# An attention loop with its statistics taken one group later, two pairs of slots for the exponentials, and a rebuilt end

**Profile.** One profiled execution on the slowest core, in us unless ns is written; L12 is line 12 of the kernel. 1 busy time (PEld: TensorE's weight loads), 2 busy tenths in 40 slices (PEclk: granted clock), 3 DMA queues, 4 the chain that ended last, 5 costly groups with the idle time before them and its releaser, 6 DMA issues.

```text
span 975.0 us, 16673 instructions
## 1 busy us (share of the span) xinstructions
PE 635.8 (65%) x5953; PEld 445.9 (46%) x6037; DVE 670.6 (69%) x1893; ACT 430.7 (44%) x890; POOL 205.5 (21%) x165
## 2 busy tenths in 40 slices
PE   4948666666225269100007037999999999999998
PEld 4933222222111247000007037677765676777776
DVE  7576333333579894789997988465665777888775
ACT  2325223222287615543346132556554545454453
POOL 3000333333314450012210002677600000000000
PEclk9999877777755559655557565899999999999999
DMA  7000000000000100000004000000000000001000
GB/s 181 22 1 1 1 1 1 1 1 1 1 1 1 34 10 1 1 9 11 0 21 133 0 0 1 1 2 1 1 2 2 12 1 12 11 0 33 0 12 12
DMA packets 20748, 13.13 MB, mean 13 GB/s; under 512 B 1580, under 2 KB 19240, under 8 KB 20680
## 3 DMA queue, kind: packets, MB, share of 16 engines
q1 hardware_dynamic: 20680, 12.27, 4.6%
HBM read 9.12 MB, written 2.10 MB: 12 GB/s over the span
## 4 chain that ended last, share of the span: by engine, by line
PE 39%; DVE 27%; issue 4%; ACT 3%; POOL 1%; SPq 0%; DVEq 0%; DMA 0%; ACTq 0%; POOLq 0%
PE PS L1485 7%; PE PS L1500 6%; PE PS L1502 6%; PE PS L1501 6%; PE PS L1486 6%; DVE Bm L1069 5%; DVE rowm L1081 5%; PE PS L1484 4%; DVE A L1064 4%; DVE hmm L1006 2%; DVE hmm L1007 2%; DVE A L723 2%; DVE xn_w L723 1%; PE PS L1518 1%; ACT A L624 1%
## 5 line engine op out<-in xcount | busy, mean ns | idle before, releaser
L686 ACT ACTIVATE A<-PS,small_t 128x512 f32<-128x512 f32 x256 | 168.7, 688 | 125.7 <-PE PS L1486 124.2
L1500 PE MATMUL PS<-kT_w,A 128*128 128x128 bf16 x1024 | 174.9, 219 | 0.9 <-DVE A L1175 0.9
L1501 PE MATMUL PS<-kT_w,A 128*128 128x128 bf16 x1024 | 174.8, 219 | 0.0
L1502 PE MATMUL PS<-kT_w,A 128*128 128x128 bf16 x1024 | 174.8, 219 | 0.0
L1175 DVE TENSOR_TENSOR A<-A 128x512 bf16<-128x512 f32 x192 | 123.5, 689 | 12.0 <-ACT A L686 10.8
L1500 PEld LDWEIGHTS PS<-kT_w,A 128*128 128x128 bf16 x1024 | 100.2, 98 | 12.7 <-issue 4.8
L1501 PEld LDWEIGHTS PS<-kT_w,A 128*128 128x128 bf16 x1024 | 100.2, 98 | 6.5
L1437 PE MATMUL PS<-identf,slab 128*128 128x128 f32 x128 | 20.0, 309 | 125.2 <-ACT xn_w L653 121.8
L1485 PE MATMUL PS<-A,xn_w 128*128 128x512 bf16 (+1 forms) x256 | 98.5, 385 | 3.6 <-issue 0.4
L1502 PEld LDWEIGHTS PS<-kT_w,A 128*128 128x128 bf16 x1024 | 100.2, 98 | 0.0
L1486 PE MATMUL PS<-A,xn_w 128*128 128x512 bf16 (+1 forms) x256 | 98.3, 384 | 0.0
(11 more groups left out here) (286 smaller groups left out, 1347.9 us busy)
## 6 DMA issues: line engine op xcount, KB each, us to landing
slab<-in_L_ffn_w_dram SPq DMA_DIRECT2D x16, 256.0 KB, 3.1
xs<-in_x_dram SPq DMA_DIRECT2D x4, 512.0 KB, 5.9
cs<-in_ctx_dram SPq DMA_DIRECT2D x4, 512.0 KB, 6.6
out_dram<-xs SPq DMA_DIRECT2D x8, 256.0 KB, 2.3
A<-Bm SPq DMA_DIRECT2D x9, 64.0 KB, 2.0
xn_w<-in_L_ffn_W_dram SPq DMA_DIRECT2D x2, 256.0 KB, 2.7
A<-Bm SPq DMA_DIRECT2D x4, 36.0 KB, 1.9
A<-Bm SPq DMA_DIRECT2D x4, 24.0 KB, 1.8
```

The costliest lines, as they stand in the source:

```text
L686: act.activation(hf[:, e % 2, c, :], bank(c), ACT.Gelu_apprx_tanh, bias=b1).then_inc(S["h_gelu"], 1)
L1500: pe.matmul(o, hh[:, e % 2, c, t], w2h[:, e, c, :], start=(c == 0 and k == 0), stop=False, skip_group_check=True)
L1501: pe.matmul(o, hh[:, e % 2, c, t], w2l[:, e, c, :], start=False, stop=False, skip_group_check=True)
L1502: ins = pe.matmul(o, hl[:, e % 2, c, t], w2h[:, e, c, :], start=False, stop=(c == NC - 1), skip_group_check=True)
```

**Starting point.**

- median of 3 runs: 978.51 us (978.12 to 979.17)
- the profiled execution, its own time: 976.88 us
- its span in the trace: 975.0 us
- busy: PE, DVE, ACT, POOL: 65%, 69%, 44%, 21% of the span
- mean granted TensorE clock: 0.809 of full speed
- attention loop: from about 81 to 252 us
- from its end to the first rounded matmul: to about 281 us

**Reference program.**

```
x = x + tanh(g_xattn[0]) * L0_xattn(layernorm(x), ctx, ctx, ...)     # gated mLSTM attention, 8 heads of 16
x = x + tanh(g_ffn[0])   * L0_ffn(layernorm(x), ...)                 # both matmuls on int8-like rounded values
x = x + tanh(g_xattn[1]) * L1_xattn(ctx, layernorm(x))               # alignment by dynamic time warping
x = x + tanh(g_ffn[1])   * L1_ffn(layernorm(x), ...)                 # 8 experts, gates above a k-th value

# L0_xattn, for each batch and head
s_mat  = (q @ k.T) / sqrt(16) * exp(log_d - m)
denom  = maximum(abs(sum(s_mat)), exp(-m)) + 5e-5
h      = (s_mat @ v) / denom
h      = h * rsqrt(mean(h * h) + 1e-6) * (1 + outnorm_w)

# L0_ffn: the input is rounded with a scale from its global minimum and maximum
scale = max((max(x) - min(x)) / 255, 1e-8)
```

**Patch.**

`x_stats(m)` moves from batch 4(m + 2) to the end of batch 4(m + 2) + 3; `x_range(m, ...)` moves from batch 4(m + 2) + 1 to batches 4(m + 3) and 4(m + 3) + 1, one reduction each, and `divisors` from between the two products to behind both. `decay` gets a second pair of slots (in tile A, where nothing live lies then), so that an exponential waits for the product of two batches before, not of one before. GpSimd normalizes groups 0 to 5; groups 6 and 7 go to VectorE (`late_norm`), with both square roots on ScalarE (`roots`). The square of group 7 goes from VectorE to ScalarE. The sums of the layernorm over batches 0 to 15 and their scales stand right behind the loop, ahead of everything that groups 6 and 7 need.

```diff
@@ slots
-        decay = Bm[:, 8704:9728].rearrange("p (s c) -> p s c", s=2)
+        decay = [t.rearrange("p (s c) -> p s c", s=2) for t in (Bm[:, 8704:9728], A[:, 13312:14336])]
@@ GpSimd
-            for m in range(G4 - 1):
+            for m in range(G4 - 2):
@@ ScalarE
-                if b >= 1:
-                    act.wait_ge(S["prod_done"], 2 * b + half - 1)
-                act.activation(decay[:, half, :], bank(half), ACT.Exp).then_inc(S["exp_done"], 1)
+                if b >= 2:
+                    act.wait_ge(S["prod_done"], 2 * b + half - 3)
+                act.activation(decay[b % 2][:, half, :], bank(half), ACT.Exp).then_inc(S["exp_done"], 1)
...
+            def roots(m):
+                act.wait_ge(S["osum_done"], m + 1)
+                f = fin[:, 1, 32 * m:32 * m + 32]
+                act.activation(f, f, ACT.Sqrt).then_inc(S["osqrt_done"], 1)
+
+            roots(G4 - 2)
+            ln(1, (0,))
             keep(B - 2)
             keep_turned(B - 1)
             keep(B - 1)
-            act.wait_ge(S["osum_done"], G4)
-            f = fin[:, 1, 32 * (G4 - 1):32 * G4]
-            act.activation(f, f, ACT.Sqrt).then_inc(S["osqrt_done"], 1)
-
-            ln(1, (0,))
+            squares(G4 - 1)
+            roots(G4 - 1)
             act.wait_ge(S["shift_ready"], 1)
             for b in range(16):
-                if b == 2:
+                if b == 10:
                     ln(1, (1,))
@@ VectorE, in the loop over b (g = b // 4)
-                if b % 4 == 2 and g >= 1:
-                    divisors(g - 1)
-                if b % 4 == 0 and g >= 2:
-                    x_stats(g - 2)
                 weights_of(b, 1)
...
+                if b % 4 == 0 and g >= 3:
+                    x_range(g - 3, 0)
+                if b % 4 == 1 and g >= 3:
+                    x_range(g - 3, 1)
+                if b % 4 == 2 and g >= 1:
+                    divisors(g - 1)
                 if b % 4 == 3 and g >= 1:
                     mean_squares(g - 1)
-                if b % 4 == 1 and g >= 2:
-                    x_range(g - 2, 0)
-                    x_range(g - 2, 1)
+                if b % 4 == 3 and g >= 2:
+                    x_stats(g - 2)
@@ VectorE, behind the loop (new, whole; m = G4 - 1)
+            def late_norm(m):
+                t = osq[:, m % 2]
+                th = t.rearrange("p (m w) -> p m w", w=DH)
+                f = fin[:, 1, 32 * m:32 * m + 32]
+                dve.wait_ge(S["osqrt_done"], m - G4 + 3)
+                link(dve.reciprocal(f, f))
+                link(dve.tensor_tensor(th, heads(m)[:, :, 0:DH], last(f, DH), ALU.mult))
+                link(dve.tensor_tensor(four(t), four(t), rep(onw_b[:], 4), ALU.mult))
+                dve.tensor_tensor(g4(xs, m), g4(xs, m), four(t), ALU.add).then_inc(S["x2_ready"], 1)
             ln_stats(1, 0)
+            x_range(m - 2, 0)
+            x_range(m - 2, 1)
             ln_scales(1, 0)
...
+            late_norm(m - 1)
+            divisors(m)
+            x_stats(m - 1)
+            mean_squares(m)
+            x_range(m - 1, 0)
+            x_range(m - 1, 1)
+            late_norm(m)
+            x_stats(m)
+            link(x_range(m, 0))
             ln_stats(1, 1)
+            link(x_range(m, 1))
             ln_scales(1, 1)
```

More of the change, by code:

```diff
@@ L893, in weights_of @@
                 dve.tensor_tensor(smat[:, b % 2, half, :].rearrange("p (j c) -> p j c", j=2),
-                                  decay[:, half, :].rearrange("p (j c) -> p j c", j=2),
+                                  decay[b % 2][:, half, :].rearrange("p (j c) -> p j c", j=2),
                                   PS[:, 2 + 2 * half:4 + 2 * half, 0:256], ALU.mult).then_inc(S["prod_done"], 1)
@@ L944, in _ @@
                     ts(wqb, wtmp, MAGIC, None, ALU.subtract).then_inc(S["wq_ready"], 1)
+                if b % 4 == 0 and g >= 3:
[4 more added lines that the diff above has]
+                    divisors(g - 1)
                 if b % 4 == 3 and g >= 1:
                     mean_squares(g - 1)
-                if b % 4 == 1 and g >= 2:
-                    x_range(g - 2, 0)
-                    x_range(g - 2, 1)
-            m = G4 - 1
[L952 to L967, removed]
+                if b % 4 == 3 and g >= 2:
[9 more added lines that the diff above has]
+                dve.tensor_tensor(g4(xs, m), g4(xs, m), four(t), ALU.add).then_inc(S["x2_ready"], 1)
+            m = G4 - 1
             ln_stats(1, 0)
-            x_stats(m)
-            x_range(m, 0)
-            link(x_range(m, 1))
+            x_range(m - 2, 0)
+            x_range(m - 2, 1)
             ln_scales(1, 0)
```

**Effect.** The edit saved 7.4% of the run time.

The changed kernel takes 906.0 us (median of 4 runs, 905.18 to 906.73) against 978.78 (978.12 to 979.17) for the kernel before on the same chip: ratio 0.9257, interval 0.9241 to 0.9273. The profiled execution took 905.67 us, 71.2 less than the 976.88 of before; the sum had 68.1.

A forecast was written before the change was run, and what follows sets the result against it. Bound: VectorE's waits for GpSimd's `xs` in the attention loop, stalling TensorE and lowering its clock. Loop 63.9 plus end 4.2 gives 68.1 off 976.88, 908.8; plus 1.63 median offset, 910.4 us, range 907 to 918.

The forecast's parts named there:

- The loop: Attention loop: VectorE's six waits for GpSimd and the low clock behind them go, 3.26 us a batch, 63.9 us gained.
- The load of sums and statistics: VectorE in the loop: 1.8 us of moved work makes the first product 0.8 to 0.9 us late, covered; cost 0.
- The overload rival: Loop: 1.8 us of sums and statistics uncovered in six groups costs 10.7 us, 921; chance 0.06, mostly partial.
- GpSimd beside VectorE: Loop: products stay at 0.69 us beside GpSimd; divisors may stand up to 0.8 us, covered; cost 0.
- The slots: Second pair of slots for exponentials waiting for products: between 0 and 1.7 us gained, taken as 0.
- The end: Behind the loop to the first rounding: 3.5 us earlier at `mm_ready` plus 0.8 at ScalarE, 4.2 us taken.
- What follows isn't changed and only comes earlier.: Behind the end: rounding, first matmul and gelu keep their length; no gain or loss counted.
- The median against the profiled execution: Whole run: median of the runs lies 1.63 us above the profiled execution, added to 908.8 for 910.4.
- blocking: Rival in the loop: no product starts during GpSimd's 3.57 us, 15.4 us lost in six groups, 926; chance 0.04.
- no part of the old waits was left: Rival in the loop: `x2_ready` comes later than four batches, 1 us left in each group, 916; chance 0.03.
- the clock never fell in the loop: Rival: TensorE does not keep its clock without rests, loop loses 84.6 us, 995; chance 0.01.
- The second pair helps: Rival in the loop: TensorE's 0.22 us before its exponents is due to a slot, 6.6 us gained, 904; chance 0.04.

The follow-up runs named there:

- later_statistics_alone: Kernel before with only the new places of statistics, ranges and divisors in the loop, one slot pair, old end: 912.94 us against 978.92.
- two experiments: Kernel before with only the second pair of slots: 978.62 us; changed kernel with one pair of slots again: 907.47 us.
- with fillers: Kernel before with three one-column memsets added at the start of VectorE's queue: 977.85 us against 979.06.
- new_end_alone: Changed kernel with statistics, ranges and divisors of the loop back in their old places, two slot pairs and rebuilt end kept: 968.64 us, ratio 0.9895.
- changed_kept_warm: Changed kernel with idle matmuls on TensorE where it waits around the path products and before the second half of the transposed tokens: 907.08 us.

**Why the prediction was right, and where it was not.**

**The loop (63.9 forecast).** Right: 63.7. The six waits of the earlier trace rows are gone and the clock is 1.00 throughout. The chain is 3.2 us ahead of the statistics (3.3 forecast), and the pace of batches 2 to 7 in the earlier trace rows holds for all. `later_statistics_alone` shows it by itself: its loop falls by 63.4 us.

**The load of sums and statistics (0).** Right, and the cover that is left was put too small. Sums and statistics hold the queue for 1.6 us (134.17 to 135.77) and not 1.8, so the first product was 0.6 late and not 0.8 to 0.9, and the second was on time. A further reduction of 0.6 us cost only 0.3 us in the whole loop. The overload rival counted six groups; behind the sixth, in batch 31, no product follows, so only five could have paid.

**GpSimd beside VectorE (0).** Right in both halves. The products keep 0.69 us. The divisors, which read SBUF twice, take 1.00 us at 183.07 beside GpSimd's last addition and 0.20 at 192.92 without it, 0.8 as forecast. The Trainium skill, "GPSIMD Engine Reference", section 8, names operations with two SBUF inputs as those that contend with GpSimd, and the trace agrees.

**The slots (0).** Right, by two experiments. The 0.2 us of TensorE in each batch stays with either number of slots, so it is not a slot that it waits for.

**The end (4.2 forecast, 5.1 measured).** The mechanism held and the size was off. Up to `mm_ready` it gave 4.3 us (23.8 to 19.5) instead of 3.5. The sum had named two waits that go, and a third was not in it: VectorE's wait for the root of the layernorm, which the waits of the kernel before have and those of the changed kernel don't:

```profile
DVE lnt L740 <- ACT lnt L493: 0.4, 1, 0.4
```

In the changed kernel ranges stand between the small sums and their inverse (201.32 behind 201.23), so the root is hidden. The other 0.4 lies in pieces that were priced too high. In the queue the two ranges of group 5 take 1.18 us and not 1.36 (188.92 to 190.10), its statistics 0.78 and not 0.87, the normalization of group 6 2.45 and not 2.52, and the 0.1 for a further wait is not seen. From `mm_ready` to the rounding it gave 0.8 as forecast, with ScalarE ready at 205.18 (205.0 forecast). The three late copies of ScalarE cost nothing.

**"What follows isn't changed and only comes earlier."** This step failed. The middle did follow it to a tenth (294.8 in both), but behind it 2.6 us were gained, which the sum put at nothing without a term. One "issue" wait of VectorE went because the change adds instructions ahead of it: 1.1 us. Another 1.5 went with TensorE's clock: from the path in the first profile of the changed kernel, from the last stretch (1.7) in the second. Which stretch has it differs between two executions of one kernel, but all eight profiles with a short loop have such a gain and none of the five with a long one. Why is open.

**The median against the profiled execution (1.63).** This step failed too. The offset was taken over from before, but there it came from the profiled execution itself: it began its scores at 82.7 us, where the later profiles of the same kernel, untouched and with fillers, did at 84.5 and 83.3. The untouched one took 978.32 us, 1.44 more than the first, and spent 1.8 more before its scores. In the changed kernel the median is 0.33 above the profiled execution. That is 1.3 of the 4.4 us. The rest is 0.9 of the end, 1.1 of the "issue" wait, 1.5 of the path, less 0.3 at the start and 0.2 in the loop, together 3.0, with a tenth of rounding.

None of the rivals came in. Neither overload (921) nor blocking (926) took place, the end gave more and not less, no part of the old waits was left (916), and the clock never fell in the loop. "The second pair helps" (904) has a number near the result, but its mechanism is refuted.

**What stays open.** The 2.7 us of `new_end_alone` by its medians; why path and last stretch are together some 1.6 us shorter whenever the loop is short, with the clock falling at the start of the last stretch in three of eight such executions and in all five with a long loop; and where `changed_kept_warm` lost its gain outside the profiled execution.

**What to carry to other kernels.**

When a wait stands in the queue of an engine that feeds the one at full load, its price is not its length (6 x 9.06 = 54 us) but the distance to the pace before the first such wait, here 63.9 us: the clock was low behind the waits too (0.79 over a group, 1.00 without them). Read that pace from the start of the same loop. A sum against one profiled execution came out within a microsecond for each stretch whose queues were followed row by row, but one execution is itself 1 to 2 us away from another, and stretches that the diff leaves alone gained 2.6 us here: take the start of the loop and the clock of unchanged stretches from a second execution, and leave the range room for both, before the last 0.2% are promised. When two executions differ in single stretches, compare their sums as well before calling a gain chance.

**What the runs showed of the hardware.**

- VectorE stood 2.0 to 2.7 us at one place in its stream with nothing to wait for, and three memsets of one column some 800 us earlier took one of the two longest away: 1.1 us less in the last stretch.
- Two executions of one kernel can differ in the moment at which TensorE's clock rises relative to the work (clock 1.00 or 0.74 in the same window), which took 1.5 us out of one stretch and put 1.7 into another.
- With TensorE 4.00 of 4 us busy the clock was 0.75 in one window and 0.50 in the next (538 to 546 us of `changed_kept_warm`); with 4.00 and 3.86 of 4 us busy it was 0.50 over the same 8 us of the changed kernel.
- A small operation of VectorE with two SBUF inputs took 1.00 us beside a GpSimd addition and 0.20 without.
